# Probabilities times V in three rounded passes for every head of a gated cross-attention layer

## The edit

Every head's product with V now has three float32r passes; V is kept as v_hi and v_lo only, each pair of heads around a block of shared ones. Every step has both exponentials, the rounded one first, and a difference on GpSimd. The rounded probabilities have 4 buffers, the exact ones 3 (the last step of an element uses the context's raw tile), p_lo 2 as before. ScalarE copies K once into each tile's first plane, and a DMA repeats it in the second. The reciprocal of the sums is taken in place. The shared net's bias is added to the residual by GpSimd, and each expert's bias, weighed, is added to its tile by VectorE; the matmuls that added both biases, and the turning of the weights for them, are gone.

```diff
-        v = sb_a("v", [P, CC, PAIRS // 2, 3, DH])
-        v_hi = sb_a("v_hi", [P, CC, PAIRS // 2, 3, DH], F32R)
-        v_lo = sb_a("v_lo", [P, CC, PAIRS // 2, 3, DH], F32R)
-        probs = sb_a("probs", [P, NP, NQ])
+        v_hi = sb_a("v_hi", [P, CC, PAIRS, 3, DH], F32R)
+        v_lo = sb_a("v_lo", [P, CC, PAIRS, 3, DH], F32R)
+        probs = sb_a("probs", [P, NE, NQ])
...
+            def repeat_k(b, p, half):
+
+                cols = slice(512 * half, 512 * half + 512)
+                for e in range(2):
+                    rows = slice(DH * e, DH * e + DH)
+                    sp.wait_ge(k_sb, 2 * ((b * PAIRS + p) * KH + half) + e + 1)
+                    sp.dma_start(k2[p % 2][e][rows, 1, cols].bitcast(F32), k2[p % 2][e][rows, 0, cols].bitcast(F32)
+                                 ).then_inc(k_again, 16)
...
+            sp.wait_ge(out_full, 2 * BATCH)
+            sp.dma_start(b2r[:], b2.rearrange("e d -> (e d)").partition_broadcast(P)
+                         .rearrange("p (e d) -> p e d", d=D)).then_inc(w_late_in, 16)
...
+            def add_bias(g):
+                pool.wait_ge(tgbs_ok, 1)
+                pool.wait_ge(b_xn, g * TT + TT)
+                nc.gpsimd.tensor_tensor(x1[:], x1[:], tgbs[:, :].unsqueeze(1).broadcast_to([P, TT, D]), ALU.add
+                                        ).then_inc(xbias_ok, 1)
...
-                nc.gpsimd.tensor_tensor(oT[:, p, :], oT[:, p, :], rden[:], ALU.mult).then_inc(o_norm, 1)
+                nc.gpsimd.tensor_tensor(oT[:, p, :], oT[:, p, :], denp[:], ALU.mult).then_inc(o_norm, 1)
...
-                k = split_steps(b, s)
-                pool.wait_ge(exp_done, b * STEPS + s + 1)
-                pool.wait_ge(p_hi_ok, k + 1)
-                need(pool, pv_done, b * STEPS + s - 1)
-                nc.gpsimd.tensor_tensor(p_lo[:, s % 2, :], probs[:, s % NP, :], p_hi[:, s % NP, :].bitcast(F32),
+                n = b * STEPS + s
+                pool.wait_ge(exp_done, n + 1)
+                pool.wait_ge(p_hi_ok, n + 1)
+                need(pool, pv_done, n - 1)
+                nc.gpsimd.tensor_tensor(p_lo[:, s % 2, :], exact(s), p_hi[:, s % NP, :].bitcast(F32),
                                         ALU.subtract).then_inc(p_lo_ok, 1)
...
-                        if t >= CC:
-                            p_low(b, w * WIN + t)
+                        p_low(b, w * WIN + t)
...
-                    nc.scalar.copy(k2[p % 2][e][rows, :, cols], ps[rows, :].unsqueeze(1)
-                                   .broadcast_to([DH, 2, 512])).then_inc(k_sb, 1)
+                    nc.scalar.copy(k2[p % 2][e][rows, 0, cols], ps[rows, :]).then_inc(k_sb, 1)
...
-                nc.scalar.activation(probs[:, s % NP, :], psS[s % 2][:], ACT.Exp, scale=SCALE).then_inc(exp_done, 1)
-                if s % WIN >= CC:
-                    nc.scalar.activation(p_hi[:, s % NP, :], psS[s % 2][:], ACT.Exp, scale=SCALE).then_inc(p_hi_ok, 1)
+                nc.scalar.activation(p_hi[:, s % NP, :], psS[s % 2][:], ACT.Exp, scale=SCALE).then_inc(p_hi_ok, 1)
+                need(act, p_lo_ok, n - NE + 1)
+                nc.scalar.activation(exact(s), psS[s % 2][:], ACT.Exp, scale=SCALE).then_inc(exp_done, 1)
...
+            def bias_tile(j, i):
+                e = dve.value_load(tile_e_i[0:1, bass.ds(j, 1)], min_val=0, max_val=E - 1)
+                dve.wait_ge(w_sum, j + 1)
+                need(dve, c_y, j - 1)
+                nc.vector.tensor_scalar(bias[i][:], b2r[:, bass.ds(e, 1), :].rearrange("p a d -> p (a d)"),
+                                        weight[:, bass.ds(j, 1)], None, ALU.mult).then_inc(c_bias, 1)
...
-                if h % 2 == 0:
-                    pe.wait_ge(exp_done, b * STEPS + s + 1)
-                    nc.tensor.matmul(psO[0][:], beside_ones(v), probs[:, s % NP, :], start=(c == 0),
-                                     stop=(c == CC - 1)).then_inc(pv_done, 1)
-                else:
-                    pe.wait_ge(p_hi_ok, split_steps(b, s) + 1)
-                    nc.tensor.matmul(psO[1][:], beside_ones(v_hi), p_hi[:, s % NP, :], start=(c == 0), stop=False)
...
+                pe.wait_ge(p_hi_ok, b * STEPS + s + 1)
+                nc.tensor.matmul(psO[h % 2][:], beside_ones(v_hi), p_hi[:, s % NP, :], start=(c == 0), stop=False)
+                nc.tensor.matmul(psO[h % 2][:], beside_ones(v_lo), p_hi[:, s % NP, :], start=False, stop=False)
+                pe.wait_ge(p_lo_ok, b * STEPS + s + 1)
+                nc.tensor.matmul(psO[h % 2][:], beside_ones(v_hi), p_lo[:, s % 2, :], start=False, stop=(c == CC - 1)
+                                 ).then_inc(pv_done, 1)
...
-                    last_one = nc.tensor.matmul(ps[:, i * D:i * D + D], combT[:, mine], b2r[:], start=False, stop=True)
...
-B_CT, B_RANK, B_SLOTS = (2, 11), (2, 14), ((2, 15), (3, 0), (3, 1), (3, 2))
+B_BIAS, B_RANK, B_SLOTS = (2, 2), (2, 14), ((2, 15), (3, 0), (3, 1), (3, 2))
```

More of the change, by code:

```diff
@@ L45 @@
 NP = 4
+NE = 3
 FC = FF // P
@@ L83, in flamingo_layer @@
         bs1c = sb("bs1c", [P, FC])
-        b2r = sb("b2r", [E + 1, D])
         gate = sb("gate", [P, DCH, E])
         tgbo = sb("tgbo", [P, D])
+        tgbs = sb("tgbs", [P, D])
         gains = sb("gains", [P, 2])
@@ L180, in flamingo_layer, with exact @@
         w_raw = [oT[:, i, :] for i in range(4)]
+        def exact(s):
+            return ctx_raw_t[:, 0:NQ] if s == STEPS - 1 else probs[:, s % NE, :]
         ctx_rest0 = probs[:, 0:2, :].rearrange("p a n -> p (a n)")
         denp = sb_a("denp", [P, NQ])
-        rden = sb_a("rden", [P, NQ])
         only_a.close()
@@ L189, in flamingo_layer @@
         b1r = sb("b1r", [P, E, FF])
+        b2r = sb("b2r", [P, E, D])
         cnt = sb("cnt", [P, E])
@@ L215, in flamingo_layer @@
         hidT = sb("hidT", [P, FC, P])
+        bias = [sb(f"bias{i}", [P, D]) for i in range(2)]
         ys = [sb(f"ys{i}", [P, D]) for i in range(2)]
@@ L238, in flamingo_layer @@
         w_late_in = sem("w_late_in")
+        k_again = sem("k_again")
         v_full, v_sb, xt_full, xt_sb = sem("v_full"), sem("v_sb"), sem("xt_full"), sem("xt_sb")
@@ L246, in flamingo_layer @@
             sem("b_stat"), sem("b_lnstat"), sem("b_var"), sem("b_rstd"), sem("b_xn"), sem("b_half"))
-        b_xt, b_xt_sb, g_full, g_z, g_exp, g_step, comb_ok, cT_full, cT_sb = (
-            sem("b_xt"), sem("b_xt_sb"), sem("g_full"), sem("g_z"), sem("g_exp"), sem("g_step"), sem("comb_ok"),
-            sem("cT_full"), sem("cT_sb"))
+        b_xt, b_xt_sb, g_full, g_z, g_exp, g_step, tgbs_ok, xbias_ok, c_bias = (
+            sem("b_xt"), sem("b_xt_sb"), sem("g_full"), sem("g_z"), sem("g_exp"), sem("g_step"), sem("tgbs_ok"),
+            sem("xbias_ok"), sem("c_bias"))
         f1_full, h_sb, f2_full, acc_ok = sem("f1_full"), sem("h_sb"), sem("f2_full"), sem("acc_ok")
@@ L263, in flamingo_layer @@
         out_rows = out.rearrange("b n d -> (b n) d")
-        N_SMALL, N_LATE = 4, 3
+        N_SMALL, N_LATE = 4, 2
         block = ctx.enter_context(nc.Block())
@@ L305, in _ @@
             sp.dma_start(bs1c[:], bs1).then_inc(late_in, 16)
-            sp.dma_start(b2r[0:E, :], b2).then_inc(late_in, 16)
-            sp.dma_start(b2r[E:E + 1, :], bs2.rearrange("(a d) -> a d", a=1)).then_inc(late_in, 16)
+            sp.dma_start(tgbs[:], bs2.partition_broadcast(P)).then_inc(late_in, 16)
             def max_to_row(b, h):
@@ L313, in max_to_row @@
                 sp.dma_start(to.rearrange("o (p t) -> o p t", t=TT), mcol[:, h % 2, :].bitcast(F32)).then_inc(m_row[h % 2], 16)
+            def repeat_k(b, p, half):
[5 more added lines that the diff above has]
+                                 ).then_inc(k_again, 16)
             def element(b, first, last):
                 for w in range(PAIRS):
+                    ahead = not (last and w == PAIRS - 1)
+                    nb, np_ = (b, w + 1) if w < PAIRS - 1 else (b + 1, 0)
                     if w == 0 and not first:
@@ L320, in element @@
                         load_x(b + 1)
+                    if ahead:
+                        for half in range(KH):
+                            repeat_k(nb, np_, half)
                     if w == PAIRS - 1 and not first:
@@ L323, in element @@
                     if w == 1 and not last:
+                        if not first:
+                            sp.wait_ge(p_lo_ok, b * STEPS)
                         load_ctx(b + 1)
@@ L327, in element @@
                     for e in range(2):
-                        if not (last and w == PAIRS - 1):
-                            max_to_row(b if w < PAIRS - 1 else b + 1, 2 * ((w + 1) % PAIRS) + e)
+                        if ahead:
+                            max_to_row(nb, 2 * np_ + e)
+            for half in range(KH):
+                repeat_k(0, 0, half)
             for e in range(2):
@@ L438, in element @@
                             rstd_of(ln_var, ln_rstd, b + 1)
+                        if (w, t) == B_BIAS and not first:
+                            add_bias(b - 1)
```

(93 more changed lines are left out.)

21 lines of the change are left out of this document (1 added, 20 removed).

## The computation

```python
sim = jnp.einsum('bihd,bjhd->bhij', q, k) * SCALE
attn = jax.nn.softmax(sim, axis=-1)
out = jnp.einsum('bhij,bjhd->bihd', attn, v).reshape(B, Nq, 512) @ Wo + bo
...
h = jax.nn.relu(jnp.einsum('td,efd->tef', xf, w1) + b1)
eo = jnp.einsum('tef,egf->teg', h, w2) + b2
y = jnp.einsum('te,teg->tg', comb, eo)               # comb: two weights per token
y = y + jax.nn.relu(xf @ ws1.T + bs1) @ ws2.T + bs2
...
x = x + tanh(g_xattn) * attention(layernorm(x), ctx)
x = x + tanh(g_ffn) * moe(layernorm(x))
```

## The kernel as it stood

| what | value |
|---|---|
| time, median of 3 runs | 1615.13 us (1613.94 to 1615.74) |
| the profiled execution's own time | 1611.54 us |
| its span | 1609.6 us |
| TensorE (PE) busy | 1536.8 us, 95% |
| VectorE (DVE) busy | 900.5 us, 56% |
| ScalarE (ACT) busy | 850.1 us, 53% |
| GpSimd (POOL) busy | 610.8 us, 38% |
| mean granted TensorE clock | 0.99 of full speed |
| GpSimd p_lo, L423, x256 | 334.8 us, 1309 ns each |
| GpSimd scatter to slots, L414, x64 | 63.3 us, 989 ns each |
| GpSimd residual addition, L401, x8 | 19.1 us, 2392 ns each |

### One profiled run, no edit

How to read it: one execution, slowest core, us unless ns; L and a number is a source line. 1 busy time by engine, 2 the same in 40 slices (tenths; PEclk the granted TensorE clock), 3 DMA queues, 4 the chain that set the end, 5 groups by cost and what they waited for, 6 DMA issues and landing times.

```text
span 1609.6 us, 25151 instructions
## 1 busy us (share of the span) xinstructions
PE 1536.8 (95%) x5912; PEld 1083.0 (67%) x5913; DVE 900.5 (56%) x2025; ACT 850.1 (53%) x1510; POOL 610.8 (38%) x556
## 2 busy tenths in 40 slices
PE   4999999999999999999999999999998789999997
PEld 3666776677677667766776677667765557677775
DVE  7567567556755674567466657665652433443433
ACT  3677666556755675666566665656664112222221
POOL 2234333434343335334433533343335324444444
PEclk9999999999999999999999999999999799999999
DMA  4000000100010001000100110010004633333432
GB/s 121 19 9 14 27 14 14 41 27 13 13 40 27 13 13 66 13 0 28 52 13 0 40 40 13 0 40 27 1 1 152 211 83 62 63 63 63 65 61 34
DMA packets 50782, 64.25 MB, mean 40 GB/s; under 512 B 15641, under 2 KB 40354, under 8 KB 50594
## 3 DMA queue, kind: packets, MB, share of 16 engines
q1 hardware_dynamic: 36002, 45.47, 9.3%
q0 software_dynamic: 13440, 16.96, 6.1%
q10 hardware_dynamic: 1280, 1.19, 0.3%
HBM read 40.18 MB, written 24.32 MB: 40 GB/s over the span
## 4 chain that ended last, share of the span: by engine, by line
PE 80%; issue 7%; ACT 6%; DVE 5%; POOL 1%; DMA 0%; ACTq 0%; POOLq 0%; DVEq 0%; SPq 0%
PE psMS L1128 9%; PE bank L1170 9%; PE bank L1336 8%; PE bank L1352 8%; PE bank L1152 6%; PE bank L1153 5%; PE bank L1221 4%; PE bank L1137 4%; PE bank L1090 3%; PE bank L1232 3%; PE bank L1178 3%; PE bank L1175 3%; PE bank L1174 3%; PE bank L1344 2%; ACT probs L563 2%
## 5 line engine op out<-in xcount | busy, mean ns | idle before, releaser
L423 POOL TENSOR_TENSOR p_lo<-probs,p_hi 128x512 fp32r<-128x512 f32 x256 | 334.8, 1309 | 673.7 <-PE bank L1170 463.2
L563 ACT ACTIVATE probs<-bank 128x512 f32<-128x512 f32 x512 | 297.0, 599 | 255.5 <-PE bank L1153 241.1
L738 DVE TENSOR_REDUCE mhalf<-psMS 128x1 f32<-128x512 f32 x512 | 329.2, 685 | 146.9 <-PE psMS L1128 145.1
L1152 PE MATMUL bank<-q,k 128*128 128x512 f32 x512 | 261.5, 511 | 6.3 <-issue 2.7
L1170 PE MATMUL bank<-probs,v 128*128 128x512 f32 x512 | 261.2, 591 | 0.0
L1128 PE MATMUL psMS<-k,q 128*128 128x512 f32 x512 | 217.1, 499 | 5.7 <-DVE mhalf L738 2.6
L1153 PE MATMUL bank<-q,k 128*128 128x512 f32 x512 | 201.7, 394 | 0.0
L1128 PEld LDWEIGHTS psMS<-k,q 128*128 128x128 f32 x512 | 151.7, 309 | 66.8 <-DVE mhalf L738 23.5
L565 ACT ACTIVATE p_hi<-bank 128x512 fp32r<-128x512 f32 x256 | 152.9, 597 | 0.0
L1152 PEld LDWEIGHTS bank<-q,k 128*128 128x128 f32 x512 | 97.2, 190 | 76.0 <-issue 40.1
L530 ACT CAST k<-bank 64x1024 fp32r<-64x1024 f32 x128 | 129.0, 1008 | 34.3 <-PE bank L1106 32.8
(11 more groups left out here) (187 smaller groups left out, 2246.9 us busy)
## 6 DMA issues: line engine op xcount, KB each, us to landing
xs<-slots_dram SPq DMA_DIRECT2D x72, 130.5 KB, 2.1
ctx_raw<-in_ctxT SPq DMA_DIRECT2D x8, 512.0 KB, 3.5
xin<-in_x SPq DMA_DIRECT2D x8, 512.0 KB, 4.0
x<-in_x SPq DMA_DIRECT2D x8, 512.0 KB, 3.3
out<-x SPq DMA_DIRECT2D x8, 512.0 KB, 2.7
w<-in_w1T SPq DMA_DIRECT2D x8, 512.0 KB, 7.9
w<-in_w2T SPq DMA_DIRECT2D x8, 512.0 KB, 9.9
ctx_raw<-in_ctxT SPq DMA_DIRECT2D x14, 256.0 KB, 3.8
```

What stands on the lines that cost most here:

```text
L423: nc.gpsimd.tensor_tensor(p_lo[:, s % 2, :], probs[:, s % NP, :], p_hi[:, s % NP, :].bitcast(F32), ALU.subtract).then_inc(p_lo_ok, 1)
L563: nc.scalar.activation(probs[:, s % NP, :], psS[s % 2][:], ACT.Exp, scale=SCALE).then_inc(exp_done, 1)
L738: nc.vector.reduce_max(mhalf[:, h % 2, half, t:t + 1], psMS[:, 512 * half:512 * half + 512], AX.X).then_inc(mx_done, 1)
L1152: nc.tensor.matmul(psS[s % 2][:], k[:, 0, cols], q[:, 0, :], start=True, stop=False)
```

## Expected

TensorE was taken to set the pace in the attention stage, about three quarters of the span. The sum was 1615 less 61 plus 32, about 1586 us, between 1564 and 1609.

## On the chip

The edit cost 1.8% of the run time.

The changed kernel takes 1642.38 us (median of 4 runs, 1640.97 to 1645.32) against 1614.54 us of the kernel before, run beside it on the same chip: a ratio of 1.0175, 95% interval 1.0158 to 1.0193. The prediction was 1586 us, in a range of 1564 to 1609.

What follows compares the result with a forecast made beforehand.

Steps and rivals of the forecast that it cites:

- What comes off TensorE: Attention stage: even-head steps at 1.16 us save 41 us, bias matmuls 17, turning the weights some 3; together 61 us.
- ScalarE's second exponential: Attention stage, even steps: 0.49 us more each; ScalarE leads in windows with less other TensorE work, costing 10 us.
- GpSimd (forecast 20 us): Attention stage: 1.27 us difference every step, two buffers, beside scatters and additions; 2 to 3 us per batch element, 20 in all.
- The prediction's strongest way to the other side: Attention first halves: ScalarE and GpSimd hold each back 2.5 us, 80 over 32 windows, about 1634 us; slower overall given 0.10.
- K's copy by DMA and the expert stage: K's copy, issued half a window ahead, hidden; expert stage's small VectorE operation per tile and 1 MB more: 0 to 3 us.

## Looking back

### Why the prediction was wrong

The kernel took 1642.38 us where 1586 were forecast, on the other side of the 1614.54 before. The main cause: GpSimd now works in the first half of every window of the attention stage, where it had mostly been idle, and VectorE's short operations on SBUF there have to wait for it, so that K's low parts (what rounding K left over) and the row maxima reach TensorE late, and after the longest of these waits its clock falls. With GpSimd's new subtraction cut to 32 of 512 columns in the first halves and all else as in the changed kernel, the time was 1585.86 us, 56.5 less; with such a subtraction added to the kernel before, read by nobody, that kernel went from 1614.12 to 1654.07 us.

**What comes off TensorE (forecast 61 us).** An even head's step of one float32 product was to shrink from 1.32 to 1.16 us, and the bias matmuls and the turning of weights to go. It held roughly: the trace shows steps of 1.17 us. A middle batch element is 4.1 us longer (158.9 against 154.8); TensorE's waits rose by 8.6 us in it (1.5 to 10.1), and half-clock stretches cost an estimated 2.4 (34.1 us at 1.2 GHz over seven elements, half of that lost, by seven). The rest, 4.1 - 8.6 - 2.4, is an estimated 6.9 us taken off, 55 us over eight elements.

**ScalarE's second exponential (forecast 10 us).** The prediction had ScalarE lead in windows with little else for TensorE. That was right in kind, and the forecast was about half of what came: TensorE waits 2.2 us per element for it, 18 us in all. With the second exponential nearly taken away in the first halves the kernel gained 10 us only, because TensorE then waited longer for VectorE.

**V's low part (forecast nothing).** VectorE now makes it for all heads at once, 128x512 in 690 ns where it was 128x256 in 425. TensorE waits 0.9 us per element for it, 7 in all. GpSimd is not behind this: the wait stays with GpSimd's subtraction cut down, and is absent where only the unread subtraction was added. That the longer instruction makes the wait was not tried by itself.

**GpSimd (forecast 20 us) is the step that failed.** The prediction said that the difference, eight scatters and the additions of residual and bias would cost "2 to 3 us lost per batch element, 20 us in all". It counted GpSimd only as an engine whose result TensorE waits for. That part measures 1.1 us per middle element, 11 in the whole trace. What GpSimd's work does to VectorE it put at nothing: it said that all engines but TensorE have slack, and had no term for VectorE in the attention stage and none for the clock. In the first half of a third window GpSimd had been busy 2.45 us of 16.7 and VectorE 11.5, room in both; but they were not separate. In place of 20 us, the new subtractions of the first halves cost 56.5, by the run that cut them, TensorE's own waits for their results included:

- one application of the layernorm on VectorE (128x256) went from 441 to 913 ns, and an addition of 4 numbers per partition from 166 to 1561 ns, ending within 0.02 us of GpSimd's bias addition in the one stretch that was compared;
- K's low part waited behind them in VectorE's order, by design just ahead of TensorE's need: 3.9 us of waits per element for K and 0.7 for the row maxima, against 0.2 and nothing before;
- the longest of these waits, 2.75 us in a third window, was followed by about 6 us at 1.2 GHz, where a rounded matmul of 512 columns costs 0.43 us instead of 0.23. The half window there ran at a mean clock of 0.84 of full speed and took 22.0 us against 16.7.

The Trainium skill, in the page "SBUF — State Buffer", section "Who interferes with whom", has the rule for it: VectorE and GpSimd share one pair of SBUF ports as an exclusive lock; a VectorE instruction with two SBUF inputs (against a GpSimd one that reads SBUF), or a copy, cast or tensor_scalar in its two-port mode, that is issued second is blocked until GpSimd's has ended, while one with at most one SBUF input outside those modes is not touched. The traces agree with it on both sides: the 128x4 addition of two SBUF tiles (166 to 1561 ns), a 128x32 cast (182 to 587) and the layernorm's tensor_scalar (441 to 913) were held up, and the reciprocals (929 ns before, 928 after), the row maxima (685 and 684 ns) and K's low part, which reads PSUM and SBUF (689 and 688 ns), were not. Which mode an instruction ran in, no trace here shows.

**The prediction's strongest way to the other side** named 1634 us, near the outcome, by another road: ScalarE and GpSimd holding TensorE through the score banks and the p_lo buffers, in every window. Those two waits together are 3.3 us per element; the largest losses, 4.6 and 1.7 us, sat in two half windows out of eight, and on VectorE.

**K's copy by DMA and the expert stage (forecast 0 to 3 us)** held. The 128 copies landed in 2.3 us each and TensorE never waited for one; the tail from the last score matmul to the end is 371.9 us before, 372.0 after. Within it the wait for the first expert tile grew from 5.2 to 9.5 us, which what came off the work ahead of it hid; why it grew was not tried.

Neither of two simple moves repairs it. GpSimd's bias addition moved ten steps later gave 9 us, the layernorm moved six steps later 3, within the noise of its runs, both together 12 (1630.72 us). With the layernorm moved, the delay came back at the next result that VectorE owes TensorE, since VectorE's short routing operations (the choice of experts) stand in the same stretch and meet the subtractions. How much each of them costs was not tried singly.

### What to carry to other kernels

Before giving an idle GpSimd stretch more SBUF work, look at which VectorE operations stand in the same stretch and what TensorE waits for behind them: there, a 0.17 us operation can come to last as long as the GpSimd operation beside it. The sign in a profile is a VectorE group whose mean time has grown although its shape has not; it shows as busy time and not as a wait. And if TensorE's slack ahead of such a result is small, price the wait, and with it the clock that it may cost: here an estimated 2.4 us per element on top of 8.6 us of waits.

### What the runs showed of the hardware that was not expected

- The blocking does not follow an operation's size: additions of 128x4 float32 went from 166 to 1561 ns on average, while 128x128 reciprocals stayed at 928.
- A recorded idle gap of 2.75 us on TensorE, behind gaps of 0.20 us at 418 us and 0.56 at 421, was followed by 1.2 GHz; in the kernel before, where no gap in a middle element is above 1.3 us, the clock stayed at 2.4 GHz from 34 to 1245 us. A gap's length alone does not settle it: with the bias addition later the wait at that place was 1.97 us, and TensorE fell to the half clock in five of seven elements too, while in the kernel before gaps of 2.69 and 2.65 us at 42 and 48 us, in the first element, were not followed by a fall.
- Relieving a second bottleneck made the first one costlier: with ScalarE's new work cut, TensorE's waits for K's low part ahead of its next K product rose from 16.6 to 31.5 us.
